# Where the third head group's query projection stands in an attention and mixture-of-experts layer

## The chip, the cores and the metric

The program runs on the eight cores of one Trainium2 chip. No core talks to another: each computes 256 of the 2048 tokens of the output. The time of a run is that of its slowest core, in microseconds (us) on the device. Engines are named as in the profile: PE (TensorE, matmuls), PEld (its weight loads), DVE (VectorE), ACT (ScalarE), POOL (GpSimd), and SP (SyncE), which here only starts DMAs.

## What is computed

The layer is causal attention with 16 heads of 64 that share one set of keys, which are also the values, followed by a mixture of experts; both are wrapped in a layer norm and a residual. Cut to what matters here:

```python
q   = (x @ Wq).reshape(b, n, 16, 64).transpose(0, 2, 1, 3) * scale
kv  = concat([null_kv, x @ Wkv])              # one head of keys = values
sim = where(causal_mask, -max, einsum('bhid,bjd->bhij', q, kv))
attn = softmax(sim)                           # row maximum, exp, row sum
out = einsum('bhij,bjd->bhid', attn, kv) @ Wout
x   = x + layernorm(out)
x   = x + layernorm(moe(layernorm(x)))        # 8 experts, top 2, one shared
```

Here x is (2, 1024, 128); a core has 256 queries of one batch row and all 1024 keys of it.

## The kernel before

The 16 heads are worked off in four **quads** of four heads, q = 0 to 3. A quad goes through these stages:

- *queries(q)* on PE: six matmuls (L779) project the quad's queries into one bank of `misc`. They are numbers split into a high and a low part: ACT rounds the high half out of the bank into `q_split` (`high_queries`, L579, two instructions), then DVE subtracts and writes the low half (`low_queries`, L1177, two instructions).
- *maxima*: 14 units (`maximum_unit`, L794 on PE; `maxima`, L1188 with a mask or L1192 without, on DVE) give each row's largest score. After the last one DVE takes the maximum over the parts (`whole_maxima`, `m_all`, L1199), PE turns it (`turn_maxima`, "mt", L802), and DVE spreads the result into rows of `q_hi` (`spread_rows`, L1213, two instructions, "the marks" of the change's title). They ride along as extra rows of the low half of the next matmul, so that its scores come out with the maximum taken off.
- *steps*: blocks of scores. `score(s)` on PE (L837 with the high part, L841 with the low part, L865 the mask, L869 to L871 the edge), exp on ACT (L662, L669, L674), sums on POOL (L419), and `weigh(s)` on PE (L893, L900), which multiplies with the values. Quad 0 has steps 0 to 5, quads 1 and 2 five each (6 to 10 and 11 to 15), quad 3 six.
- *denominators* ("den", L808) and their use on DVE.

The maxima of quad q+1, and the queries of quad q+2, are made while quad q runs its steps. A table says behind which step ("position") of a quad each such piece stands: FIRST_FILL for quad 0 and FILL for the others. On PE, in the turn of position p, `score` of the next step comes first, then the first two pieces of the table's row, then `weigh` of this step, then the rest of the row. At a quad's last position all the pieces come before the next quad's first score. ACT takes `high_queries` one step behind the table's position, after that step's exp. DVE takes the same list in its own order. The work of all engines is in program order; nothing moves at run time.

Other names on which the order rests: the pieces share three banks of `misc` in turn (MB = 3): a piece may start when the piece three before it has been read out (L1188 or L1192 for a unit of maxima, L1177 for queries). The first unit of quad 2's maxima needs both low halves of quad 2's queries. `score(6)`, the first of quad 1, needs the marks for its low part. ACT's queue also holds `sel` (a copy of a constant of 72 x 1792, L685) behind step 5, and the rounding of the experts' weights (`wu_hi`, L584). DVE's queue holds two reductions, `w_sum` (L1314) and `x_sum` (L1316), at the start of quad 1. SP moves the high half of the queries into `q_hi` by a DMA for quads 1 to 3 (L430), between its loads of `w_up` (L456). POOL also splits `w_up` (`wu_lo`, L480), of which it can start one when ACT has rounded the high half.

Of the kernel before, what the change touches and what calls it, by code (L numbers as in the profile page):

```python
# [61 lines left out]
def sandwich_layer(nc, x_own, x_keys, wq, wide_f, wide_b, wout, w_up, sw2, w2, select, out):  # L62
# [24 lines left out]
    PIECES = pieces_of_hidden(E, HID, SHID)  # L87
    NPC = len(PIECES)
    SHARED = [i for i, (_, _, gate) in enumerate(PIECES) if gate is None]
    gated = {i: n for n, i in enumerate(i for i in range(NPC) if i not in SHARED)}  # L90
    GATES = select.shape[1]
# [26 lines left out]
    def total(parts):  # L118
        return sum(QH * (t1 - t0) for _, t0, t1 in parts)
# [43 lines left out]


    MB = 3
    FIRST_FILL = {1: ["max"] * 3, 2: ["max"] * 5, 3: ["max"] * 5 + ["q"], 4: ["max"] * 1, 5: ["mt"]}

    WARM = (24, 3, 3, 8)
    FILL = {0: ["max"] * 4, 1: ["max"] * 4 + ["q"], 2: ["max"] * 5, 3: ["max", "den", "mt"], 4: []}
# [1 line left out]
    def fill_of(q):  # L171
        if q == QUADS - 1:
            return {0: [("den", q - 1, 0)]}
        made, count = {}, 0
        for pos, kinds in (FILL if q else FIRST_FILL).items():
            made[pos] = []
            for kind in kinds:
                if kind == "den":
                    if q > 0:
                        made[pos].append(("den", q - 1, 0))  # L180
                elif kind == "q":
                    if q + 2 < QUADS:
                        made[pos].append(("q", q + 2, 0))
                else:
                    made[pos].append((kind, q + 1, count if kind == "max" else 1))
                    count += kind == "max"
        assert count == U
        return made
# [21 lines left out]
    with ExitStack() as ctx:  # L210
# [63 lines left out]
        keys_pieces = keys_both[:].rearrange("p i n -> p (i n)")[:, 0:2 * N].rearrange("p (i d) -> p i d", d=D)  # L274
        BEHIND = min(NPC - 1, early_pieces.shape[1] - NPC)
        assert BEHIND + keys_pieces.shape[1] >= NPC and all(rows == P for _, rows, _ in PIECES[:-1])

        def down_low_part(i0, i1):
# [875 lines left out]
        def _(dve):  # L1154
            links = [0]

            def link(ins):

                links[0] += 1
                ins.then_inc(vec, 1)  # L1160
                dve.wait_ge(vec, links[0])
# [10 lines left out]
            def low_queries(q):  # L1172
                bank = pairs_of(query_bank(q))
                for odd in range(2):
                    part = queries_of(q_split, q, odd)
                    dve.wait_ge(q_high, 2 * q + odd + 1)
                    dve.tensor_tensor(part[DH:P], bank[odd * DH:(odd + 1) * DH], part[0:DH].bitcast(F32),  # L1177
                                      ALU.subtract).then_inc(q_low, 1)

            def maxima(q, i):  # L1180
                g, _, n, slot, masked = units[i]
                dve.wait_ge(unit_filled, U * q + i + 1)
                if i == 0 and q:

                    dve.wait_ge(m_ready, q + 1)
                part, bank = m_part[:, g, slot:slot + 1], misc[:, use_no["max", q, i] % MB, 0:n]
                if masked:
                    dve.tensor_tensor_reduce(out=bank, in0=bank, in1=maskn[:, 3 * P + 2 - n:], scale=1.0,  # L1188
                                             scalar=LOWEST, op0=ALU.add, op1=ALU.max, accum_out=part
                                             ).then_inc(unit_max, 1)  # L1190
                else:
                    dve.tensor_reduce(part, bank, AX_X, ALU.max).then_inc(unit_max, 1)  # L1192

            def whole_maxima(q, groups=slice(0, KB), n=U):
                dve.wait_ge(unit_max, U * q + n)
                if q or groups.start:

                    dve.wait_ge(mt_filled, q + 1 if q else 1)
                dve.tensor_reduce(m_all[:, groups], m_part[:, groups, :], AX_X, ALU.max).then_inc(m_ready, 1)  # L1199

            def spread_rows(q, half):

                turned_max = misc[DH:DH + KB, use_no["mt", q, half if q == 0 else 1] % MB, 0:P]
                dve.wait_ge(mt_filled, half + 1 if q == 0 else q + 2)
                if q >= 2:

                    dve.wait_ge(scores_ready, start[q - 1])
                if q < 2 and half == 0:

                    dve.wait_ge(rows_cleared, 1)  # L1210
                rows = q_hi[DH:DH + KB, q % 2, :].rearrange("p (g n) -> p g n", g=KB)
                groups = slice(half * KB // 2, (half + 1) * KB // 2)
                dve.tensor_tensor(rows[:, groups, :], turned_max.unsqueeze(1).broadcast_to([KB, KB // 2, P]),  # L1213
                                  delta_sb[DH:DH + KB, groups].unsqueeze(2).broadcast_to([KB, KB // 2, P]), ALU.mult
                                  ).then_inc(rows_ready, 1)
# [24 lines left out]
            def normalize_quad(q):  # L1240
                normalize(q, misc[:, use_no["den", q, 0] % MB, :], slice(0, HALF), slice(2 * q, 2 * q + 2),
                          slice(0, TOK), o_sb[:, q % 2, :], True)
# [67 lines left out]
            for q in range(QUADS - 1):  # L1310
                if q == 1:

                    dve.wait_ge(wout_loaded, 16)
                    link(dve.tensor_reduce(w_sum[:], wout_sb[:], AX_X, ALU.add))  # L1314
                    dve.wait_ge(own_loaded, 16)
                    dve.tensor_reduce(x_sum[:], x_sb[:], AX_X, ALU.add).then_inc(x_summed, 1)  # L1316
                    dve.wait_ge(x_summed, 1)
                work = [use for pos, made in sorted(fill_of(q).items()) for use in made]
                for use in [use for use in work if use[0] == "den"]:

                    work.remove(use)
                    work.append(use)
                for kind, of, i in work:
                    if kind == "q":
                        low_queries(of)
                    elif kind == "max":
                        maxima(of, i)
                        if i == U - 1:
                            whole_maxima(of)
                    elif kind == "mt":  # L1330
                        for half in range(2):
                            spread_rows(of, half)
                    elif kind == "den":
                        normalize_quad(of)
# [167 lines left out]
```

## Time and profile before

| | us |
|---|---|
| median of 3 runs | 129.35 (129.09 to 129.54) |
| the profiled execution | 130.24 |
| span of its slowest core, core 2 | 128.4 |
| spans of all cores | 124.8 to 128.4 |
| PE, DVE, POOL, ACT busy on core 2 | 116.6, 90.9, 79.9, 77.4 |

The span runs from the first to the last instruction of a core; the profiled execution's own time is 1.84 us longer. Rows give the start and the busy time of an instruction or of several merged ones ("x3"), and in brackets how long the engine sat idle before and whose event ended that. Ends of matmuls are modelled and overlap with the next one's start, so stretches on PE are best measured from start to start. Quad 0's steps lie at about 22 to 42 us of core 2, those of quad 1 at 40 to 58.

### The profile page before, as it was taken

What the parts mean: (1) busy time and instruction counts of PE and PEld (TensorE: products, weight loads), DVE (VectorE), ACT (ScalarE), POOL (GpSimd) and SP (SyncE); (2) the same over time, 40 slices, a digit from 0 to 9 for tenths busy, and PEclk for the clock granted to TensorE, in tenths of its full rate; (3) what the DMA queues carried; (4) which work ended last, traced back from release to release, by engine and by line L of the source; (5) the groups of instructions that cost most, each with busy time, mean ns of one, the idle gap of its engine ahead of it and who ended that gap; (6) DMA issues with size and microseconds to landing.
All of it is one profiled execution on the core that took longest, in us unless ns stands there. A gap on an engine that the chain in (4) does not pass through costs nothing.

```text
span 128.4 us, 2343 instructions; the slowest of 8 cores (124.8 to 128.4 us)
## 1 busy us (share of the span) xinstructions
PE 116.6 (91%) x788; PEld 83.7 (65%) x788; DVE 90.9 (71%) x251; ACT 77.4 (60%) x166; POOL 79.9 (62%) x82
## 2 busy tenths in 40 slices
PE   6966999999887999999999999999989999999970
PEld 2324846677563676546654566779479999988950
DVE  5539278877878476875656995766548588999923
ACT  4017497756366848215866335065759799965581
POOL 6003574098998489991889809239190599957800
PEclk9999599999999999999999999999999999999999
DMA  3889999827204160030000000000000000000001
GB/s 75 145 251 276 202 229 316 239 37 226 82 0 120 20 190 0 0 84 0 0 5 0 0 0 0 8 0 0 0 5 0 0 0 0 5 3 0 0 0 41
DMA packets 6703, 8.21 MB, mean 64 GB/s; under 512 B 412, under 2 KB 5596, under 8 KB 6692
## 3 DMA queue, kind: packets, MB, share of 16 engines
q1 hardware_dynamic: 6692, 8.07, 25.0%
q8 instruction: 6, 0.10, 0.3%
q14 instruction: 5, 0.04, 0.1%
HBM read 7.15 MB, written 0.13 MB: 57 GB/s over the span
## 4 chain that ended last, share of the span: by engine, by line
PE 58%; POOL 11%; DVE 10%; issue 7%; DMA 5%; ACT 4%; POOLq 1%; SPq 1%; DVEq 0%
POOL probs L545 11%; PE o_ps L893 11%; PE misc L794 8%; PE scores L841 7%; PE scores L837 6%; DMA xk_sb<-x_keys 5%; PE scores L1098 4%; PE misc L893 3%; PE misc L808 2%; DVE misc L1188 2%; PE misc L779 2%; DVE q_hi L1213 2%; PE misc L941 2%; PE scores L865 2%; PE scores L950 1%
## 5 line engine op out<-in xcount | busy, mean ns | idle before, releaser
L419 POOL TENSOR_TENSOR psums<-psums,probs 128x512 f32<-128x512 f32 (+6 forms) x27 | 29.9, 1106 | 11.1 <-ACT probs L669 5.0
L669 ACT ACTIVATE probs<-scores 128x512 f32<-128x512 f32 (+3 forms) x20 | 15.2, 767 | 13.2 <-PE scores L865 7.3
L545 POOL TENSOR_TENSOR probs<-probs,comb_wide 128x256 f32<-128x256 f32 x22 | 18.5, 872 | 6.6 <-ACT comb_wide L740 4.5
L1188 DVE CUSTOM_DVE_ANT_0 misc<-misc,wideb_sb 128x258 f32<-128x258 f32 (+2 forms) x32 | 14.6, 470 | 9.5 <-PE misc L794 9.4
L480 POOL TENSOR_TENSOR wu_lo<-wu_raw,wu_hi 128x752 fp32r<-128x752 f32 x8 | 14.3, 1787 | 3.4 <-ACT wu_hi L584 3.4
L837 PE MATMUL scores<-q_split,keys_both 128*128 128x512 f32 (+3 forms) x48 | 15.9, 363 | 0.0
L841 PE MATMUL scores<-q_hi,keys_both 128*128 128x512 f32 (+3 forms) x48 | 15.1, 354 | 0.7 <-DVE q_hi L1213 0.6
L1404 DVE TENSOR_TENSOR q_split<-probs,q_hi 128x256 fp32r<-128x256 f32 (+1 forms) x24 | 14.9, 642 | 1.2 <-ACT q_hi L728 1.2
L1192 DVE TENSOR_REDUCE m_part<-misc 128x1 f32<-128x384 f32 (+2 forms) x24 | 12.9, 552 | 0.8 <-PE misc L794 0.7
L794 PE MATMUL misc<-keys_both,q_split 128*128 128x258 f32 (+5 forms) x42 | 11.6, 361 | 0.6 <-DVE m_part L1188 0.6
L893 PE MATMUL o_ps<-probs,v_sb 128*64 128x256 f32 (+6 forms) x108 | 12.0, 352 | 0.0
L728 ACT ACTIVATE q_hi<-probs 128x256 fp32r<-128x256 f32 (+1 forms) x24 | 9.6, 417 | 3.0 <-POOL probs L545 3.0
L662 ACT ACTIVATE psums<-scores 128x512 f32<-128x512 f32 (+1 forms) x6 | 4.4, 740 | 11.1 <-PE scores L865 7.2
L841 PEld LDWEIGHTS scores<-q_hi,keys_both 128*128 128x128 f32 x48 | 8.9, 188 | 3.0 <-issue 1.6
L1098 PE MATMUL scores<-xo_hi,wu_hi 128*128 128x256 f32 (+1 forms) x46 | 9.6, 290 | 0.8 <-DVE probs L1398 0.4
L1398 DVE TENSOR_TENSOR probs<-xk_sb,scores 128x256 f32<-128x256 f32 (+1 forms) x23 | 9.2, 410 | 1.4 <-ACT xk_sb L717 1.4
L837 PEld LDWEIGHTS scores<-q_split,keys_both 128*128 128x128 f32 x48 | 8.6, 188 | 1.9 <-issue 0.8
L893 PEld LDWEIGHTS o_ps<-probs,v_sb 128*64 128x64 f32 x108 | 6.5, 136 | 4.7 <-issue 2.9
L794 PEld LDWEIGHTS misc<-keys_both,q_split 128*128 128x128 f32 x42 | 6.6, 189 | 4.3 <-issue 2.4
L950 PE MATMUL misc<-key_scale 128*128 128x512 bf16 x27 | 8.5, 482 | 1.0 <-POOL eps_sb L469 1.0
L717 ACT ACTIVATE xk_sb<-scores 128x256 f32<-128x256 f32 (+1 forms) x23 | 8.6, 381 | 1.1 <-DVE probs L1398 0.8
L1098 PE MATMUL scores<-xo_hi,wu_lo 128*128 128x256 f32 (+1 forms) x46 | 9.1, 279 | 0.0
(195 smaller groups left out, 263.6 us busy)
## 6 DMA issues: line engine op xcount, KB each, us to landing
wu_raw<-w_up SPq DMA_DIRECT2D x8, 376.0 KB, 6.2
q_hi<-q_split SPq DMA_DIRECT2D x3, 256.0 KB, 4.8
wout_sb<-wout SPq DMA_DIRECT2D x1, 512.0 KB, 9.9
heads_out<-select SPq DMA_DIRECT2D x1, 504.0 KB
psums<-wq SPq DMA_DIRECT2D x1, 384.0 KB, 7.1
xk_sb<-x_keys SPq DMA_DIRECT2D x2, 128.0 KB, 3.0
xk_sb<-x_keys SPq DMA_DIRECT2D x1, 256.0 KB, 6.8
wideb_sb<-wide_b SPq DMA_DIRECT2D x1, 168.5 KB, 6.5
```

What stands on the lines that cost most here:

```text
L419: eng.tensor_tensor(acc, acc, probs[:, step_no[s] % NPB, off:off + w], ALU.add).then_inc(summed, 1)
L480: pool.tensor_tensor(wu_lo[:, :, chunk(c)], wu_raw[:, c % NRAW, :, :], wu_hi[:, :, chunk(c)].bitcast(F32), ALU.subtract).then_inc(up_low, 1)
L545: pool.tensor_tensor(hidden[0:rows, i % NH, :], hidden[0:rows, i % NH, :], comb_wide[0:rows, gate, :], ALU.mult).then_inc(scaled, 1)
L669: done = act.activation(probs[:, step_no[s] % NPB, 0:total(parts) - first], step_cols(s)[:, first:total(parts)], ACT.Exp)
L794: mm = pe.matmul(bank[:, 0:n], queries_now[:, g * P:(g + 1) * P], k_hi[:, c0:c0 + n], start=True, stop=True)
L837: pe.matmul(dst, k_hi[:, kb * P:(kb + 1) * P], q_split[:, q % QB, cols], start=first, stop=False, skip_group_check=True)
L841: return pe.matmul(dst, k_lo[:, kb * P:(kb + 1) * P], q_hi[:, par, cols], start=False, stop=True, skip_group_check=True)
L893: mm = pe.matmul(bank[odd * DH:(odd + 1) * DH, dst], v_sb[:, kb, :], parity_of(src, odd), start=kb == 0 and (t0 == 0 or q == QUADS - 1), s ...
L1098: mm = pe.matmul(up_bank(i)[0:rows, m, :], weights[:, m, c0:c0 + rows], tokens[:], start=m == 0 and weights is wu_hi and tokens is xo_hi, ...
L1188: dve.tensor_tensor_reduce(out=bank, in0=bank, in1=maskn[:, 3 * P + 2 - n:], scale=1.0, scalar=LOWEST, op0=ALU.add, op1=ALU.max, accum_out ...
L1192: dve.tensor_reduce(part, bank, AX_X, ALU.max).then_inc(unit_max, 1)
L1404: dve.tensor_tensor(hidden_lo[0:rows, i % NHS, :], hidden[0:rows, i % NH, :], hidden_hi[0:rows, i % NHS, :].bitcast(F32), ALU.subtract).th ...
```

## The change

Quad 2's query projection leaves position 3 of quad 0, where it was the last of six pieces, and goes to position 4, behind the 14th and last unit of quad 1's maxima. On DVE the low halves of these queries, which stood ahead of that unit, go to the end of quad 0's list, behind the marks for quad 1.

```diff
-    FIRST_FILL = {1: ["max"] * 3, 2: ["max"] * 5, 3: ["max"] * 5 + ["q"], 4: ["max"] * 1, 5: ["mt"]}
+    FIRST_FILL = {1: ["max"] * 3, 2: ["max"] * 5, 3: ["max"] * 5, 4: ["max"] * 1 + ["q"], 5: ["mt"]}
...
-                for use in [use for use in work if use[0] == "den"]:
+                for use in [use for use in work if use[0] == ("den" if q else "q")]:
 
                     work.remove(use)
                     work.append(use)
```

The second edit changes quad 0 alone: its list has no "den", and the other quads' lists are sorted as before.

On PE the six matmuls stood between three units of maxima (rows "128x386" and "128x384 x2") and `score(5)`:

```order
 L794 MATMUL misc<-keys_both,q_split 128x386
 L794 MATMUL misc<-keys_both,q_split 128x384 x2
-L779 MATMUL misc<-early 128x256 x6
 L837 MATMUL scores<-q_split,keys_both 128x384
 L841 MATMUL scores<-q_hi,keys_both 128x384
```

They leave this place, and stand one position on, between the last unit of the maxima ("128x258") and `weigh(4)`:

```order
 L871 MATMUL scores<-wideb_sb 8x32
 L794 MATMUL misc<-keys_both,q_split 128x258
+L779 MATMUL misc<-early 128x256 x6
 L893 MATMUL o_ps<-probs,v_sb 64x256 x2
 L893 MATMUL o_ps<-probs,v_sb 64x128 x2
```

So `score(5)` and the last unit now come six matmuls earlier, and `weigh(4)` and what follows stand where they stood. On DVE, in the same stretch (the first rows are the last units of the maxima, the last two open quad 1):

```order
 L1188 ISA m_part 128x1
 L1192 TENSOR_REDUCE m_part<-misc 128x1 x2
-L1177 TENSOR_TENSOR q_split<-misc,q_split 64x2x8x32 x2
 L1188 ISA misc,m_part<-misc,wideb_sb 128x258
 L1188 ISA m_part 128x1
 L1199 TENSOR_REDUCE m_all<-m_part 128x8
 L1213 TENSOR_TENSOR q_hi<-misc,wide_sb 8x512 x2
+L1177 TENSOR_TENSOR q_split<-misc,q_split 64x2x8x32 x2
 L1314 TENSOR_REDUCE w_sum<-wout_sb 128x8
 L1316 TENSOR_REDUCE x_sum<-x_sb 128x2
```

The low halves now follow the marks and precede `w_sum`. On ACT, around the exp of steps 4 (128x768) and 5 (128x512):

```order
 L669 ACTIVATE probs<-scores 128x768
-L579 ACTIVATE q_split<-misc 64x2x8x32 x2
 L584 ACTIVATE wu_hi<-wu_raw 128x2x376
 L669 ACTIVATE probs<-scores 128x512
 L674 ACTIVATE probs_edge<-scores 8x32
+L579 ACTIVATE q_split<-misc 64x2x8x32 x2
 L685 ACTIVATE sel<-heads_out 72x1792
```

The high halves leave the place ahead of the experts' weights and of step 5's exp, and stand between that step's edge and the copy of `sel`. POOL's and SP's instructions are in the order they had.

## Rows read from the trace of the kernel before

**Rows 1.** The page of the slowest core: its head.
```profile
span 128.4 us, 2343 instructions; the slowest of 8 cores (124.8 to 128.4 us)
...
PE   116.6 (91%) x788; PEld 83.7 (65%) x788; DVE 90.9 (71%) x251; ACT 77.4 (60%) x166; POOL 79.9 (62%) x82
```

**Rows 2.** Chain of waits, core 2, end of quad 0: start us, us, what.
```profile
36.25 0.60 ACT q_split L579
...
38.89 0.19 DVE m_all L1199
```

**Rows 3.** Timeline of PE, core 2: start us, us, instruction, [idle before <-what ended it].
```profile
34.06 0.79 PE L794 MATMUL misc<-keys_both,q_split 128*128 128x386 f32 x3
35.23 0.99 PE L779 MATMUL misc<-early 128*128 128x256 f32 x6 [0.37 <-DVE m_part L1188]
36.05 0.34 PE L837 MATMUL scores<-q_split,keys_both 128*128 128x384 f32 x1
...
36.96 0.38 PE L794 MATMUL misc<-keys_both,q_split 128*128 128x258 f32 x1
37.27 0.87 PE L893 MATMUL o_ps<-probs,v_sb 128*64 128x256 f32 x8
39.12 0.39 PE L802 MATMUL misc<-wide_sb,m_all 128*8 128x128 f32 x2 [0.98 <-DVE m_all L1199]
...
43.39 0.47 PE L794 MATMUL misc<-keys_both,q_split 128*128 128x130 f32 x2
...
44.81 0.56 PE L794 MATMUL misc<-keys_both,q_split 128*128 128x386 f32 x2
```

**Rows 4.** Timeline of PE, core 0, the same place.
```profile
36.26 0.39 PE L802 MATMUL misc<-wide_sb,m_all 128*8 128x128 f32 x2 [0.98 <-DVE m_all L1199]
```

**Rows 5.** Timeline of PE, core 2, a quad later: three units, then a score.
```profile
52.03 0.80 PE L794 MATMUL misc<-keys_both,q_split 128*128 128x386 f32 x3
52.66 0.39 PE L837 MATMUL scores<-q_split,keys_both 128*128 128x512 f32 x1
```

**Rows 6.** Timeline of DVE, core 2.
```profile
35.03 1.01 DVE L1192 TENSOR_REDUCE m_part<-misc 128x1 f32<-128x384 f32 x2
36.88 1.41 DVE L1177 TENSOR_TENSOR q_split<-misc,q_split 64x512 fp32r<-64x512 f32 x2 [0.83 <-ACT q_split L579]
38.31 0.43 DVE L1188 CUSTOM_DVE_ANT_0 misc<-misc,wideb_sb 128x258 f32<-128x258 f32 x1
...
39.55 1.29 DVE L1213 TENSOR_TENSOR q_hi<-misc,wide_sb 8x512 fp32r<-8x512 f32 x2 [0.48 <-PE misc L802]
40.87 1.22 DVE L1314 TENSOR_REDUCE w_sum<-wout_sb 128x8 f32<-128x1024 f32 x1
42.12 0.42 DVE L1316 TENSOR_REDUCE x_sum<-x_sb 128x2 f32<-128x256 f32 x1
43.83 0.30 DVE L1188 CUSTOM_DVE_ANT_0 misc<-misc,wideb_sb 128x130 f32<-128x130 f32 x1 [1.29 <-PE misc L794]
```

**Rows 7.** Timeline of ACT, core 2.
```profile
37.37 0.82 ACT L584 ACTIVATE wu_hi<-wu_raw 128x752 fp32r<-128x752 f32 x1
...
38.78 1.69 ACT L685 ACTIVATE sel<-heads_out 72x1792 fp32r<-72x1792 f32 x1
41.50 1.03 ACT L662 ACTIVATE psums<-scores 128x1024 f32<-128x1024 f32 x1 [1.03 <-PE scores L865]
```

**Rows 8.** Timeline of POOL, core 2.
```profile
39.57 1.53 POOL L419 TENSOR_TENSOR psums<-psums,probs 128x384 f32<-128x384 f32 x2 [0.17 <-POOL psums L419]
...
41.41 1.78 POOL L480 TENSOR_TENSOR wu_lo<-wu_raw,wu_hi 128x752 fp32r<-128x752 f32 x1
45.02 2.11 POOL L419 TENSOR_TENSOR psums<-psums,probs 128x896 f32<-128x896 f32 x1 [1.83 <-ACT probs L669]
```

**Rows 9.** Timeline of SP's DMA queue, core 2.
```profile
43.86 10.24 SPq L430 DMA_DIRECT2D q_hi<-q_split  x2
```

**Rows 10.** Line L1177, core 2: durations in ns, min/median/max.
```profile
L1177 DVE TENSOR_TENSOR q_split<-misc,q_split x6: 683/689/695, 26.8 to 50.0; 64x512 fp32r<-64x512 f32 x6
```

## The prediction, made before the changed kernel was run

> **What bounds the kernel now.** I read the page of the slowest core first: PE is busy for 91% of a span of 128.4 us and no other engine for more than 71% [rows 1]. So time is to be had where PE stands still, and where the chain of waits leaves PE. I then took the chain around the change, at the end of quad 0. It leaves PE with the projection of quad 2's queries, goes to ACT (high halves, from 36.25), to DVE (low halves, then the last unit of quad 1's maxima and `m_all` at 38.89) and comes back to PE only at 39.12, with the turn of the maxima [rows 2, 3]. The reader should see that two of these links have nothing to do with quad 1: the queries of quad 2 are in the chain only because DVE's list has their low halves ahead of the last unit.
>
> Third, the timeline of PE there. It stands idle twice: 0.37 us before the projection, which wants a bank of `misc` that DVE hasn't read yet, and 0.98 us before the turn, for `m_all` [rows 3]. The 0.98 is on core 0 as well [rows 4], though core 0 is 2.9 us ahead there; I found both gaps alike on all cores where I looked, so they don't come from the slow start of core 2. From about 40 us on I found nothing on PE's way that starts at a fixed time: what PE waits for later is itself started by PE.
>
> **What the change moves on PE.** No instruction is added or removed, so the sum is where the turn's first matmul starts. Before, it is at 39.12. After, from start to start:
> - three units of maxima from 34.06; behind such a row the next score starts after 52.66 - 52.03 = 0.63 where nothing waits [rows 5], so `score(5)` starts at 34.69 and not at 36.05;
> - `score(5)`: 36.96 - 36.05 = 0.91, to 35.60;
> - the last unit: 37.27 - 36.96 = 0.31, to 35.91;
> - the projection: 36.05 - 35.23 = 0.82, to 36.73;
> - `weigh(4)`: its row is 0.87 long, to 37.60 [rows 3].
>
> If `m_all` is there by then, the turn starts at 37.60 and not at 39.12: **1.52 us earlier**. The two idle times alone add up to 1.35; the rest is overlap of a matmul's end with the next one's start, which a waiting PE loses and start-to-start times count. I take 1.52 and keep 1.35 as the lower end of this term.
>
> **Is `m_all` there?** DVE has the unit before it read at 35.03 + 1.01 = 36.04. The last unit's matmul starts at 35.60 and takes 0.38, so DVE starts on it at about 36.04. From the start of this unit to the end of `m_all` DVE needed 38.89 + 0.19 - 38.31 = 0.77 [rows 2, 6], so it ends at 36.8, with 0.7 us to spare. The bank that the last unit takes, and the one that the projection takes, belong to units that DVE has read by 35.6: the 0.37 us does not come back.
>
> **ACT.** Step 5's exp no longer stands behind the high halves; it runs from about 35.7. The projection starts at 35.91, and ACT got its result 36.25 - 35.23 = 1.02 later, so the high halves run at 36.93. The next instruction started 37.37 - 36.25 = 1.12 behind them, so `sel` starts at 38.05 and ends at 39.74. The first exp of quad 1 is wanted at 41.50 - 1.52 = 39.98 [rows 2, 7]. The cover is thin, 0.24 us, but before the change ACT was idle for 1.03 us there and it has slack again behind it; a few tenths late cost nothing. The 0.82 us of `wu_hi` goes ahead, into the time in which ACT waited for the projection.
>
> **DVE.** The marks keep their distance to the turn, so they run at 38.03 and end at about 39.35. The low halves follow: 1.43 from start to next start, to 40.78; then `w_sum` 1.25, to 42.03, and `x_sum` with its end at 42.45 [rows 6]. Who waits for that? PE's first unit of quad 2's maxima needs the low halves at 43.39 - 1.52 = 41.87 [rows 3]: 1.1 us of cover. DVE itself would start on that unit at 43.83 - 1.52 = 42.31 and is now 0.15 us late. The 1.29 us of idle time there is the cover for the 1.43 us that moved in. The next unit that wants this bank back is in the row at 44.81, and the first unit was read by about 44.1, so DVE may be some 0.6 us late before PE feels it. Cost: nothing, at most 0.15.
>
> **POOL and SP.** Their order stays. POOL's adds and its `wu_lo` end at 43.19 whatever PE does; its next add is wanted at 45.02 - 1.52 = 43.50 [rows 8], 0.3 us later. SP's move of quad 2's queries starts at 43.86, held by a load ahead of it and not by the high halves [rows 9], which are ready 6 us before. Neither moves.
>
> The rule of the Trainium skill that could speak against the new place of the low halves is in its page "SBUF — State Buffer", section "Who interferes with whom": VectorE and GpSimd share a pair of ports, and an instruction of VectorE with two SBUF inputs blocks, or is blocked by, one of GpSimd that reads SBUF, for its whole length. The low halves now fall beside POOL's adds from 39.57. But they read one operand from a bank of `misc` and one from SBUF, and for one SBUF input the page says there is no contention. By the rule for two inputs the sum would shrink to the 0.2 us of the first rival; by the rule for one it stays.
>
> Sum: 1.52 us earlier at the turn, nothing given back that I can find. The profiled execution would be 130.24 - 1.52 = 128.72. It is 0.89 above the median of the runs, and all cores carry the same two gaps, so I take the difference off the median: 129.35 - 1.52 = **127.8 us**, 1.2% less.
>
> **Rivals.**
> *Given back at the start of quad 1.* The low halves are blocked by POOL's two adds, until 39.57 + 1.53 = 41.10. Then `x_sum` ends at 41.10 + 1.43 + 1.25 + 0.42 = 44.2, 1.9 us late, of which 0.6 are covered: 1.3 lost, 0.2 gained, 129.1 us. For it: the new place is beside POOL's work without a pause. Against it: six instructions of this line, some of them beside POOL's, took 683 to 695 ns, all the same [rows 10].
> *Slower.* The same block, and `w_sum` held again behind POOL's `wu_lo` until 41.41 + 1.78 = 43.19. `x_sum` ends at 44.9, 2.6 us late, 2.0 lost: 0.5 slower than before, 129.8 us. It decides from the point at which DVE comes more than 1.52 + 0.6 = 2.1 us late to quad 2's maxima. Against it: before the change `w_sum` ran beside POOL's adds and took its 1.22 us.
> *It doesn't do what it says.* The turn is held by something else that the wait for `m_all` hides, and only the gap before the projection goes: 36.05 - 34.69 - 0.82 = 0.54 gained, 128.8 us. Against it: I know of no other wait there, and the same order a quad later turns without one.
> *The gain is lost further on*, in a wait that is not tied to PE: 129.35. POOL's 0.3 us is the thinnest cover, but nobody needs its sums for several us.
>
> **How the numbers follow.** Forecast, 1.35 to 1.52 gained in full: 0.80. Given back at quad 1: 0.06. Only the first gap: 0.05. Lost further on: 0.04. Slower: 0.05. The forecast alone, with the 0.15 of DVE and the scatter of the runs (0.2 up and 0.3 down), is 127.4 to 128.4. The range for 8 in 10 reaches a little towards the rivals: 127.3 to 128.8. A measurement of this kernel can tell about 0.3%, 0.4 us, from no change. Faster by more than that are the forecast, the first-gap case and a part of the first rival, 0.88; within it are the rest of that and the loss further on, 0.07; slower 0.05.
>
> **What would show it.** In the profile after: no idle time ahead of L779 and of L802 at the end of quad 0; L802 some 3.5 us behind the three units and not 5.06; L1177 right behind L1213 with 0.69 us each; DVE's idle time before quad 2's first unit gone from 1.29 to nothing. I am wrong if PE waits at that unit for L1177, if L1177 or L1314 stretch beside POOL, or if L802 still waits for `m_all`.

## The result, and the profile after

| | before | after |
|---|---|---|
| median | 129.70 us (129.09 to 130.96, 17 runs) | 128.09 us (127.25 to 129.22, 17 runs) |
| ratio | | 0.9877, 95% interval 0.9853 to 0.9901 |
| spans by core, profiled execution | 124.8 to 128.4 | 123.0 to 127.0 |

The kernel is faster by 1.2%, 1.3 to 1.9 us by the interval. The 129.35 us of the table ahead of the prediction was the median of the first three of the 17 runs. Ratios here leave out the runs that lie over 1.5% above the fastest of their kernel or in which one half of the chip was slower at a lower clock; of `table_only` below these are six of 12, the profiled one among them, so that the ratios say little of what a fall of the clock costs.

The timeline of PE on core 1, the slowest after, in the stretch of [rows 3] (start us, us, instruction):

```profile
34.33 0.81 PE L794 MATMUL misc<-keys_both,q_split 128*128 128x386 f32 x3
34.97 0.34 PE L837 MATMUL scores<-q_split,keys_both 128*128 128x384 f32 x1
...
35.88 0.39 PE L794 MATMUL misc<-keys_both,q_split 128*128 128x258 f32 x1
36.10 0.89 PE L779 MATMUL misc<-early 128*128 128x256 f32 x6
36.92 0.87 PE L893 MATMUL o_ps<-probs,v_sb 128*64 128x256 f32 x8
37.72 0.39 PE L802 MATMUL misc<-wide_sb,m_all 128*8 128x128 f32 x2
...
38.98 1.01 PE L841 MATMUL scores<-q_hi,keys_both 128*128 128x512 f32 x2 [0.21 <-DVE q_hi L1213]
...
41.98 0.48 PE L794 MATMUL misc<-keys_both,q_split 128*128 128x130 f32 x2
```

No bracket stands in front of L779 or L802 any more. The turn (L802) comes 37.72 - 34.33 = 3.39 us behind the three units and not 5.06 (39.12 - 34.06), so 1.67 us earlier. From start to start the two waits account for 0.53 us (the three units, 0.64 where it was 1.17 up to the projection) and 1.05 us (`weigh(4)`, 0.80 where it was 1.85 up to the turn); the other 0.09 are the last unit, 0.22 ahead of the projection where it was 0.31 ahead of `weigh(4)`. The timeline of DVE on the same core, which answers to [rows 6]:

```profile
36.30 0.43 DVE L1188 CUSTOM_DVE_ANT_0 misc<-misc,wideb_sb 128x258 f32<-128x258 f32 x1
...
36.83 0.18 DVE L1199 TENSOR_REDUCE m_all<-m_part 128x8 f32<-128x24 f32 x1
38.14 1.29 DVE L1213 TENSOR_TENSOR q_hi<-misc,wide_sb 8x512 fp32r<-8x512 f32 x2 [1.13 <-PE misc L802]
39.46 1.41 DVE L1177 TENSOR_TENSOR q_split<-misc,q_split 64x512 fp32r<-64x512 f32 x2
40.90 1.22 DVE L1314 TENSOR_REDUCE w_sum<-wout_sb 128x8 f32<-128x1024 f32 x1
42.16 0.42 DVE L1316 TENSOR_REDUCE x_sum<-x_sb 128x2 f32<-128x256 f32 x1
42.61 0.30 DVE L1188 CUSTOM_DVE_ANT_0 misc<-misc,wideb_sb 128x130 f32<-128x130 f32 x1
```

DVE now waits for PE before the marks, 1.13 us, where it waited 0.48 before and PE waited for it. The 1.29 us of idle time ahead of quad 2's first unit are filled. ACT and POOL on the same core, answering to [rows 7] and [rows 8]:

```profile
37.02 1.21 ACT L579 ACTIVATE q_split<-misc 64x512 fp32r<-64x512 f32 x2 [0.38 <-PE misc L779]
38.14 1.69 ACT L685 ACTIVATE sel<-heads_out 72x1792 fp32r<-72x1792 f32 x1
40.10 1.03 ACT L662 ACTIVATE psums<-scores 128x1024 f32<-128x1024 f32 x1 [0.27 <-PE scores L865]
```

```profile
39.63 1.54 POOL L419 TENSOR_TENSOR psums<-psums,probs 128x384 f32<-128x384 f32 x2 [0.17 <-POOL psums L419]
...
43.61 2.65 POOL L419 TENSOR_TENSOR psums<-psums,probs 128x896 f32<-128x896 f32 x2 [0.37 <-ACT probs L669]
```

Both still wait for others there, ACT 0.27 us and POOL 0.37, so neither became the bound.

**Where the time of one run goes.** The three units lie at 30.35 to 34.06 us on the cores before, and at 30.31 to 34.33 after: 4 us of difference between cores that arise ahead of the change. The runs' times scatter with that. From the three units on, though, the cores of one kernel agree within about 0.2 us, but for the half-clock cores told of below. I therefore read every experiment also as distances from the start of that row (L794 x3), on all eight cores of one profiled execution of each. "End" is the start of DVE's last L1421. us, lowest to highest of the cores:

| kernel | turn L802 | first low part L841 | quad 2's first unit | end |
|---|---|---|---|---|
| before | 5.05 to 5.06 | 6.31 to 6.32 | 9.32 to 9.33 | 92.01 to 92.15 |
| after | 3.36 to 3.39 | 4.62 to 4.65 | 7.63 to 7.65 | 90.31 to 90.46 |
| both_edits | 3.36 to 3.39 | 4.62 to 4.65 | 7.63 to 7.66 | 90.33 to 90.45 |
| list_only | 4.06 to 4.08 | 5.32 to 5.34 | 8.33 to 8.35 | 90.95 to 91.08 |
| table_only, 5 cores | 3.36 to 3.39 | 5.57 to 5.59 | 8.57 to 8.60 | 91.28 to 91.35 |
| table_only, 3 cores | 3.36 to 3.39 | 5.57 to 5.59 | 9.49 to 10.07 | 92.81 to 92.85 |
| table_again, 6 cores | 3.36 to 3.37 | 5.57 | 8.58 to 8.59 | 91.28 to 91.41 |
| table_again, 2 cores | 3.36 to 3.37 | 5.57 | 9.76 to 10.10 | 92.79 and 94.33 |
| table_warm | 3.36 to 3.37 | 5.56 to 5.57 | 8.57 to 8.59 | 91.28 to 91.40 |
| w_sum_twice | 3.36 to 3.39 | 4.62 to 4.65 | 7.63 to 7.65 | 91.01 to 91.16 |
| x_sum_twice | 3.36 to 3.37 | 4.61 to 4.63 | 7.63 to 7.64 | 90.34 to 90.45 |
| low_later | 3.36 to 3.37 | 4.62 to 4.63 | 8.28 to 8.29 | 90.99 to 91.11 |
| two_inputs | 3.36 to 3.37 | 4.61 to 4.63 | 7.63 to 7.64 | 90.51 to 90.72 |
| weigh_split | 3.36 to 3.39 | 4.61 to 4.65 | 7.63 to 7.65 | 90.19 to 90.32 |
| next_quad_too | 3.36 to 3.37 | 4.62 to 4.63 | 7.63 to 7.64 | 90.12 to 90.22 |
| both_moves | 3.36 to 3.37 | 4.62 to 4.63 | 7.63 to 7.64 | 89.67 to 89.78 |

The mean end moved from 92.06 to 90.38: of the 1.69 us at the turn, 1.68 are still there at the end. Nothing was given back on the way.

### The profile page after: what moved, and what is told of

Read it like the earlier page. It is cut to its first block, busy times and chain, and to the rows that moved or that the text cites. A ratio compares the mean times of both kernels' runs of the same rounds, so it can differ in the third digit from the quotient of the medians.

```text
span 127.0 us, 2343 instructions; the slowest of 8 cores (123.0 to 127.0 us)
## 1 busy us (share of the span) xinstructions
PE 117.0 (92%) x788; PEld 83.9 (66%) x788; DVE 91.0 (72%) x251; ACT 77.6 (61%) x166; POOL 79.9 (63%) x82
## 4 chain that ended last, share of the span: by engine, by line
PE 60%; POOL 11%; DVE 9%; issue 7%; DMA 5%; ACT 4%; POOLq 1%; SPq 1%; DVEq 0%
PE o_ps L893 11%; POOL probs L545 11%; PE misc L794 9%; PE scores L841 8%; PE scores L837 7%; DMA xk_sb<-x_keys 5%; PE scores L1098 4%; PE misc L893 3%; PE misc L808 2%; DVE q_hi L1213 2%; PE misc L779 2%; PE scores L865 2%; PE misc L941 2%; DVE misc L1188 2%; PE scores L950 1%
## 5 line engine op out<-in xcount | busy, mean ns | idle before, releaser
L837 PE MATMUL scores<-q_split,keys_both 128*128 128x512 f32 (+3 forms) x48 | 16.5, 376 | 0.0
L841 PE MATMUL scores<-q_hi,keys_both 128*128 128x512 f32 (+3 forms) x48 | 15.7, 368 | 0.7 <-DVE q_hi L1213 0.6
L794 PE MATMUL misc<-keys_both,q_split 128*128 128x258 f32 (+5 forms) x42 | 11.6, 362 | 0.6 <-DVE m_part L1188 0.6
L841 PEld LDWEIGHTS scores<-q_hi,keys_both 128*128 128x128 f32 x48 | 9.4, 200 | 3.1 <-issue 1.6
L837 PEld LDWEIGHTS scores<-q_split,keys_both 128*128 128x128 f32 x48 | 9.1, 197 | 2.0 <-issue 0.8
L950 PE MATMUL misc<-key_scale 128*128 128x512 bf16 x27 | 9.1, 508 | 1.0 <-POOL eps_sb L469 1.0
L794 PEld LDWEIGHTS misc<-keys_both,q_split 128*128 128x128 f32 x42 | 6.6, 189 | 4.3 <-issue 2.4
```

Of the source, the lines that this page charges most:

```text
L794: mm = pe.matmul(bank[:, 0:n], queries_now[:, g * P:(g + 1) * P], k_hi[:, c0:c0 + n], start=True, stop=True)
L837: pe.matmul(dst, k_hi[:, kb * P:(kb + 1) * P], q_split[:, q % QB, cols], start=first, stop=False, skip_group_check=True)
L841: return pe.matmul(dst, k_lo[:, kb * P:(kb + 1) * P], q_hi[:, par, cols], start=False, stop=True, skip_group_check=True)
```

## The experiments

### Both edits again

Edit: none, the changed kernel as it is.

> The changed kernel again, on the chip of the next three. My theory: it is faster than before by the 1.67 us by which the turn of the maxima (L802) comes earlier behind the row of three units (L794 x3): 5.06 us in the profile before, 3.39 in the one after. So a ratio of 0.987 to 0.988, and again 3.4 us in the trace. The rival, that a part of the 1.67 us is given back later and that the difference of the runs has other grounds (the slow stretch of the clock at the start differs from run to run), expects a ratio nearer to 1, 0.990 to 0.995.

Measured: ratio 0.9904, interval 0.9866 to 0.9942 (128.66 against 129.70 us), and the distances of the table, which are those of the first profile. The two intervals overlap. Counted in runs the rival's 0.990 to 0.995 can't be excluded here; counted in the trace, the whole 1.7 us are kept up to the end.

### Each edit alone

The table alone (`table_only`) leaves DVE's line as it was:

```diff
-    FIRST_FILL = {1: ["max"] * 3, 2: ["max"] * 5, 3: ["max"] * 5 + ["q"], 4: ["max"] * 1, 5: ["mt"]}
+    FIRST_FILL = {1: ["max"] * 3, 2: ["max"] * 5, 3: ["max"] * 5, 4: ["max"] * 1 + ["q"], 5: ["mt"]}
```

> Only the table is changed; DVE keeps its list in the table's order, so the low halves of quad 2's queries stand between m_all and the marks. My theory: PE's own order gives 3.4 us from the three units to the turn, as with both edits. But the marks (L1213) now wait for the low halves, which wait for ACT's high halves: these start some 2.7 us behind the three units, the low halves run at 3.3 to 4.75, and the marks at 4.8 instead of 3.8. So 0.9 to 1.0 us of the 1.67 are lost in a new wait of PE in front of the low part of score(6) (L841), and 0.7 us is gained in all: ratio 0.994 to 0.995. Rival, the table does it all and the order of DVE's list matters little: 0.987 to 0.988.

Measured: ratio 0.9961 (0.9936 to 0.9986). PE's order gives the turn at 3.4 us, as with both edits, and then PE waits in front of the low part. Timeline of PE, core 1 of this kernel:

```profile
36.81 0.39 PE L802 MATMUL misc<-wide_sb,m_all 128*8 128x128 f32 x2
...
39.02 1.01 PE L841 MATMUL scores<-q_hi,keys_both 128*128 128x512 f32 x2 [1.16 <-DVE q_hi L1213]
```

The 0.21 us there became 1.16, since the marks stand behind the low halves, which stand behind ACT's high halves (timeline of DVE, the same core):

```profile
36.74 1.41 DVE L1177 TENSOR_TENSOR q_split<-misc,q_split 64x512 fp32r<-64x512 f32 x2 [0.63 <-ACT q_split L579]
38.19 1.29 DVE L1213 TENSOR_TENSOR q_hi<-misc,wide_sb 8x512 fp32r<-8x512 f32 x2
```

The undisturbed cores gain 92.06 - 91.31 = 0.75 us at the end, as expected; the rival (the table does it all) falls. Three cores lost 1.5 us more behind that wait, which was not expected; it has a section of its own below.

The list alone (`list_only`) leaves the table:

```diff
-                for use in [use for use in work if use[0] == "den"]:
+                for use in [use for use in work if use[0] == ("den" if q else "q")]:
```

> Only DVE's list is changed; the projection stays where it was on PE. My theory: the 0.37 us ahead of the projection stays, since its bank is waited for as before; the last unit and m_all no longer wait for the low halves, so m_all ends about 4.0 us behind the start of the three units, when PE is just through weigh(4): the turn comes at 4.05 us instead of 5.06 and its wait is gone or a few hundredths. 1.0 us gained: ratio 0.992. With the table alone 0.7 us, the two apart make 1.7, as both together. Rival, the wait for m_all is only replaced by another wait (for a bank that the low halves now hold longer): 0.996 or more.

Measured: ratio 0.9894 (0.9864 to 0.9924), 92.06 - 91.04 = 1.02 us less in the trace, as expected. Timeline of PE, core 2 of this kernel:

```profile
31.71 0.99 PE L779 MATMUL misc<-early 128*128 128x256 f32 x6 [0.36 <-DVE m_part L1188]
...
34.62 0.39 PE L802 MATMUL misc<-wide_sb,m_all 128*8 128x128 f32 x2
```

The wait of 0.98 us is gone and that ahead of the projection stayed; the rival, another wait in its place, falls. So the low halves in DVE's queue made the one wait and the projection's place made the other. 1.02 and 0.75 add up to 1.77, and both edits give 1.68: the two are nearly independent.

### How much cover is there behind the low halves?

Three kernels make DVE late at the start of quad 1. `w_sum_twice`:

```diff
                     link(dve.tensor_reduce(w_sum[:], wout_sb[:], AX_X, ALU.add))
+                    link(dve.tensor_reduce(w_sum[:], wout_sb[:], AX_X, ALU.add))
```

> The changed kernel with the reduction w_sum (L1314) made twice, so 1.25 us more on DVE at the start of quad 1. It measures the cover behind the low halves. My theory: DVE is 0.19 us late to quad 2's first unit in the profile after and would be 1.44 us late here; PE first feels it at the fourth unit, which wants the first one's bank, some 0.6 us after it could be free. So PE idles there and loses 0.3 to 0.8 us by quad 1's projection (L779). Rival, the cover is much larger than 0.6 us (DVE is not what PE waits for at the start of quad 1): nothing lost.

`x_sum_twice`:

```diff
+                    link(dve.tensor_reduce(x_sum[:], x_sb[:], AX_X, ALU.add))
                     dve.tensor_reduce(x_sum[:], x_sb[:], AX_X, ALU.add).then_inc(x_summed, 1)
```

> The changed kernel with the small reduction x_sum (L1316) made twice, 0.45 us more on DVE at the same place: 0.64 us late in all, about the cover that I stated. My theory: PE loses 0.0 to 0.1 us up to quad 1's projection. Rival, the cover is used up already by the low halves: 0.45 us lost.

`low_later`:

```diff
                     dve.wait_ge(x_summed, 1)
+                    low_queries(2)
...
                     if kind == "q":
-                        low_queries(of)
+                        if q:
+                            low_queries(of)
```

> The changed kernel with the low halves of quad 2's queries one place later on DVE, behind w_sum and x_sum instead of ahead of them. My theory: they end 8.25 us behind the start of the three units; PE comes to quad 2's first unit at 7.65 and now waits 0.6 to 0.7 us for them, of which nothing comes back. Rival: the place among these three does not matter, since DVE ends all three at the same time: nothing lost.

These three, and `two_inputs` below, ran once each, on eight cores, so they are read from the trace alone. Measured, against the changed kernel's mean end of 90.38 us: 0.71 us lost with 1.25 us more on DVE, 0.01 with 0.45 us more, 0.68 with the low halves last. The two places at which PE waits, in the timeline of PE on core 2, first of `w_sum_twice`, then of `low_later`:

```profile
41.12 0.44 PE L794 MATMUL misc<-keys_both,q_split 128*128 128x386 f32 x1
42.01 0.38 PE L794 MATMUL misc<-keys_both,q_split 128*128 128x256 f32 x1 [0.44 <-DVE m_part L1188]
```

```profile
41.39 0.50 PE L794 MATMUL misc<-keys_both,q_split 128*128 128x130 f32 x2 [0.46 <-DVE q_split L1177]
```

It is the fourth unit, for the first one's bank, and the first unit, for the low halves, as expected. In the changed kernel DVE is 0.19 us late at the first unit (42.61, where 0.44 behind PE's 41.98 would be 42.42). With 1.25 us more it is 1.44 late and 0.71 is lost: the cover is 1.44 - 0.71 = 0.73 us, and with 0.64 us late nothing is lost. All three rivals fall. The place of the low halves matters: two steps later in DVE's list would have cost 0.68 of the 1.68 us.

### Does POOL block DVE there?

`two_inputs` adds, behind the marks of quad 0's list:

```diff
+                        if q == 0:
+                            dve.wait_ge(wout_loaded, 16)
+                            link(dve.tensor_tensor(den_t[:], wout_sb[:, 0:4, :].rearrange("p a n -> p (a n)"),
+                                                   wout_sb[:, 4:8, :].rearrange("p a n -> p (a n)"), ALU.add))
```

> The changed kernel with one more DVE instruction between the marks and the low halves: a sum of two SBUF operands of 128x512 into den_t, which nobody reads. It lies beside POOL's adds, as the low halves do. By the Trainium skill, SBUF - State Buffer, section Who interferes with whom, it shares a read interface with POOL because it has two SBUF inputs, so it or a POOL add beside it is held up for up to the other's length: it takes more than the 0.69 us of the same form elsewhere (L1237), up to 1.8, or POOL's adds stretch by 0.7. The low halves (one SBUF input) keep their 0.69 us each. Rival, the number of SBUF inputs does not matter: all keep their durations. In either case low halves and what follows come that much later, as in the run with w_sum twice.

Measured: on three cores DVE's new instruction took 0.69 us and POOL's two adds 1.90 instead of the 1.54 that they take on all cores of the changed kernel; on the other five it took 0.79 to 0.82 and the adds 1.78. Timelines of DVE and of POOL, core 7, one of the three:

```profile
39.14 0.69 DVE L1335 TENSOR_TENSOR den_t<-wout_sb 128x512 f32<-128x512 f32 x1
39.86 1.41 DVE L1177 TENSOR_TENSOR q_split<-misc,q_split 64x512 fp32r<-64x512 f32 x2
```

```profile
39.32 1.90 POOL L419 TENSOR_TENSOR psums<-psums,probs 128x384 f32<-128x384 f32 x2 [0.17 <-POOL psums L419]
```

So a DVE instruction with two SBUF inputs and POOL's adds do cost each other time. On all eight cores it began ahead of these two adds. On the three it lay beside them for 0.50 us (39.14 + 0.69 - 39.32 = 0.51 on core 7), and they took 0.36 us longer; on the five it lay beside them for 0.38 us, and they took 0.24 longer. On those five it had begun 0.24 to 0.26 us before POOL's row ahead of the adds was over, and took 0.10 to 0.13 us longer itself. Each time the price is the overlap less some 0.14 us. The 0.7 us of the expectation would have needed an overlap over the instruction's whole length.

With one SBUF input, as the low halves have, both engines keep their times: L1177 is at 1.41 for its two with the new instruction and without, and beside it the adds of the changed kernel are at 1.54. That agrees with the page "SBUF — State Buffer" of the Trainium skill (section "Who interferes with whom") in which pairs of instructions contend. The rival, that the number of inputs does not matter, falls as far as these two forms go; they differ in their partitions too, 64 against 128, but `w_sum`, with 128 partitions and one SBUF input, keeps its 1.22 us and leaves POOL's `wu_lo` beside it at 1.77 (1.78 to 1.81 elsewhere in the kernel). So the prediction's rival in which POOL's adds block the low halves has no mechanism here.

The end came 0.23 us later, 0.16 on the three cores and 0.28 on the five. That tests the cover once more: DVE was 0.19 + 0.72 = 0.91 us late on the three and 0.19 + 0.84 = 1.03 on the five, which with 0.73 covered makes 0.18 and 0.30.

### Is more to be had in the same way?

PE still stands idle 0.29 us in each of quads 1 and 2 of the changed kernel, for a bank (timeline of PE, core 2 of it):

```profile
43.84 0.45 PE L794 MATMUL misc<-keys_both,q_split 128*128 128x384 f32 x1 [0.29 <-DVE m_part L1188]
...
60.37 0.44 PE L794 MATMUL misc<-keys_both,q_split 128*128 128x384 f32 x1 [0.29 <-DVE m_part L1188]
```

`weigh_split` changes one table, which says which steps' `weigh` stand at which position of quads 1 and 2:

```diff
-    WEIGH_AT = [(0,), (), (1, 2), (), (3, 4)]
+    WEIGH_AT = [(0,), (1,), (2,), (), (3, 4)]
```

> The changed kernel, and in quads 1 and 2 one weigh (L893 x4) moves from position 2 to position 1, between the second and the third unit of that position. In the profile after, PE stands idle 0.29 us there in each of the two quads, for a bank that DVE has not read (L794 before L779), as it stood 0.37 us in quad 0 before. My theory: PE loses at such a wait 0.15 us more than the idle time shows, as 0.37 us of idle time were worth 0.54; so this gives 0.3 to 0.9 us more, a ratio to before of 0.980 to 0.985. Rival: DVE is what sets the pace there, and the wait comes back at the next units of the same quad; then no more than 0.1 us, 0.987 to 0.988.

Measured: ratio 0.9876 (0.9834 to 0.9918); 90.38 - 90.23 = 0.15 us less than the changed kernel in the trace. The two waits of 0.29 are gone, and one new one stands at a later unit of quad 1 (timeline of PE, core 2):

```profile
50.17 0.44 PE L794 MATMUL misc<-keys_both,q_split 128*128 128x384 f32 x1 [0.17 <-DVE m_part L1192]
```

The expectation, 0.3 to 0.9 us, was too high, and the rival's 0.1 was nearer. `next_quad_too` makes in quad 1 what the change made in quad 0:

```diff
-    FILL = {0: ["max"] * 4, 1: ["max"] * 4 + ["q"], 2: ["max"] * 5, 3: ["max", "den", "mt"], 4: []}
+    FILL = {0: ["max"] * 4, 1: ["max"] * 4, 2: ["max"] * 5, 3: ["max", "q", "den", "mt"], 4: []}
...
-                for use in [use for use in work if use[0] == ("den" if q else "q")]:
+                for use in sorted((use for use in work if use[0] in ("den", "q")), reverse=True):
```

> The changed kernel with only the second of the two moves: quad 3's projection and low halves later, in the same way as quad 2's. The first of the two waits of 0.29 us stands ahead of a unit and not ahead of the projection, so my theory is that it stays, and that little is gained: 0.0 to 0.2 us from the three units to the end. Rival, the projection is what makes the units wait, as in quad 0: 0.4 us or more.

Measured: ratio 0.9883 (0.9845 to 0.9920), 0.21 us less than the changed kernel in the trace, at the upper end of what was expected (0.0 to 0.2); both waits of 0.29 us stayed. The trace shows the gain next to the projection's old place and its new one (core 2, from start to start): behind the unit that waits, the next matmul comes after 0.28 us where it was 0.42 ahead of the projection, and the last unit takes 0.22 ahead of the projection where it took 0.32. `both_moves` has the edits of both:

> The changed kernel with weigh_split's move, and the same change made once more in quad 1: quad 3's queries are projected behind the last unit of quad 2's maxima, with their low halves behind the marks, ahead of the denominators' use on DVE. With weigh_split alone the trace showed the two 0.29 us gone but a new wait of 0.17 us at the ninth unit in quad 1, because DVE was late behind quad 3's low halves, and 0.16 us gained from the three units to the end (90.22 against 90.38 us). My theory: with the low halves out of the way DVE keeps up and the 0.17 us go too; 0.3 to 0.6 us less than the changed kernel in the trace from the three units of quad 0 to the end, ratio to before 0.983 to 0.986. Rival: the low halves, now between the marks and the denominators' use, make DVE late at quad 3's first maxima, with some 0.2 us of idle time there less than they need, and PE gives it back: no more than 0.2 us less.

Measured: ratio 0.9829 (0.9787 to 0.9871), 128.22 us against 130.52, and 90.38 - 89.71 = 0.67 us less than the changed kernel in the trace: more than the 0.3 to 0.6 expected, and more than the 0.15 and the 0.21 of the two apart. The waits fit that: the two of 0.29 us, which `next_quad_too` left, are gone, and so is the one of 0.17 that `weigh_split` left. It is the fastest of the kernels here by the trace; by the times of the runs its interval still touches that of the changed kernel. From the three units to the end of quad 3, no wait of PE for a bank of `misc` is left; the 0.21 us ahead of the low part (L841), for the marks, stayed in each quad. Timeline of DVE, core 2, with the low halves of quad 3 (L1177) in their new place:

```profile
49.66 1.29 DVE L1213 TENSOR_TENSOR q_hi<-misc,wide_sb 8x512 fp32r<-8x512 f32 x2 [1.33 <-PE misc L802]
50.99 1.41 DVE L1177 TENSOR_TENSOR q_split<-misc,q_split 64x512 fp32r<-64x512 f32 x2
52.43 0.72 DVE L1221 STREAM_TRANSPOSE den_t<-misc 128x512 f32<-128x512 f32 x1
...
54.82 0.29 DVE L1188 CUSTOM_DVE_ANT_0 misc<-misc,wideb_sb 128x130 f32<-128x130 f32 x1
```

DVE's idle time ahead of quad 3's first unit is used up, as it was in quad 0, and the rival's late DVE stays without effect, within the cover that was measured above.

### The clock behind a long wait

In `table_only` three of eight cores were 1.5 us late behind the wait of 1.16 us. The stretches of core 0 of this kernel (after the stretch's length come PE, PEld, DVE, ACT and POOL busy, the granted clock of PE, the share and rate of DMA):

```profile
33.00:36.00 3.00, 2.00 (x14) 0.90 (x13) 2.26 (x6) 2.71 (x3) 2.85 (x3) 1.00 0.19 29
36.00:38.00 2.00, 1.80 (x11) 1.14 (x11) 1.94 (x4) 0.78 (x2) 1.74 (x4) 0.83 0.41 149
38.00:40.00 2.00, 2.00 (x12) 1.65 (x11) 0.33 (x1) 0.90 (x2) 1.71 (x1) 0.50 0.00 0
40.00:42.00 2.00, 2.00 (x12) 1.15 (x10) 0.74 (x4) 1.09 (x2) 0.00 (x0) 0.82 0.39 74
42.00:44.00 2.00, 2.00 (x15) 1.71 (x13) 0.98 (x4) 0.90 (x2) 1.69 (x1) 1.00 0.73 260
```

PE idled for 1.0 of the first 3 us, came back at full clock at 36.16, and was at half of it, 1.2 GHz instead of 2.4, from about 37.3 to 40.7, with work the whole time. Two kernels tell an accident from a cause. `table_again` is the same kernel, and `table_warm` fills the wait with matmuls that nobody uses:

```diff
+                    if s == start[1]:
+                        keep_warm(4, misc[:, use_no["max", 2, 0] % MB, :])
                     if q == 0:
                         pe.wait_ge(kv_low, 1 if pos == 0 else 2)
```

> The kernel with the table changed alone, once more, as the control of table_warm. My theory: the fall of the clock behind the 1.16 us wait comes back on one to five of the eight cores, and costs each 1.5 us. Rival: it was an accident of that one execution, and no core shows it.

> The kernel with the table changed alone, and four matmuls without use (bf16, 512 columns, into the free bank of misc) in PE's wait between the high and the low part of score(6). With the table alone PE stood idle for 1.16 us there, and on three of eight cores the granted clock was at 0.5 for some 3.4 us behind that wait, which cost these cores 1.5 us more. My theory: the idle time is what let the clock fall. With the wait filled, no core shows a clock under 1.00 between 34 and 60 us; all cores take the same 91.3 us from the three units to the end, as the five undisturbed ones did. Rival: the clock fell for another reason (it falls on some cores in the first 30 us of all kernels here), and some cores show it again.

Measured: `table_again` has it on two cores, once for 1.5 us and once for 3.0 (ratio 0.9958, 0.9919 to 0.9997); over both traces the half clock began 1.1 to 2.0 us behind the end of the wait. `table_warm` has it on none: the wait is down to 0.28 us of idle time, the clock is 1.00 between 34 and 60 us on every core, and the ends are those of the undisturbed cores, 91.28 to 91.40 (ratio 0.9967, 0.9925 to 1.0008). Timeline of PE, core 0:

```profile
36.95 1.04 PE L952 MATMUL misc<-key_scale 128*128 128x512 bf16 x4
38.26 1.01 PE L841 MATMUL scores<-q_hi,keys_both 128*128 128x512 f32 x2 [0.28 <-DVE q_hi L1215]
```

So five of 16 cores with the wait of 1.16 us, none of eight with it filled, and none of the 88 cores of the other eleven traces. Their longest waits from 34 us on were shorter: 0.98 us on the eight cores of the kernel before, at most 0.50 on the other 80. That speaks for the wait as the cause. With five in 16, none of eight has a chance of some 5% by luck alone, and the cores of one execution need not be independent, so it is well supported and not certain; nothing here shows why it struck five cores and spared eleven. In the first 25 us the clock falls on some cores of every kernel here, and that was not looked into. The page "TensorE: Matmul & The Clock Gate" of the Trainium skill (section "What's actually happening") has the clock throttled by default and released by activity; the direction seen here agrees, lower behind idle time and full with the wait filled. In the runs' times the filled wait made no difference that can be told (0.9967 against 0.9958).

## Why the prediction was right, and where it missed

Forecast were 127.8 us, 127.3 to 128.8, and 1.52 us less; measured were 128.09 us and a ratio that stands for 1.6 us.

- *What bounds.* Right: two links of the chain had nothing to do with quad 1. `list_only` took out the one and left the other.
- *The sum on PE.* 3.54 us were forecast from the three units to the turn, 3.39 measured (core 1). Three units 0.64 (forecast 0.63), `score(5)` 0.91 (0.91), projection 0.82 (0.82). Two terms were mis-sized. The last unit took 0.22 and not 0.31: ahead of the projection the next matmul starts sooner than ahead of `weigh`. And `weigh(4)` took 0.80 and not 0.87, its busy time with the overlap at its end; the prediction goes from start to start and there used an end.
- *`m_all` in time.* Forecast 0.7 us to spare. It ended at 37.01, PE came at 37.72.
- *ACT, POOL, SP.* Forecast slack 0.24 us on ACT and 0.3 on POOL; measured idle 0.27 and 0.37. ACT's queue with `sel` in it was the thinnest cover, not POOL's as the rivals have it, and held. SP's move of the queries stayed where it was, 9.6 to 9.8 us behind the three units (9.80 before).
- *DVE.* Forecast 0.15 us late with 0.6 covered; measured 0.19 late and 0.73 covered.
- *Nothing given back.* Right to a few hundredths: 1.69 at the turn, 1.68 at the end.
- *The rivals.* Given back through blocking by POOL: L1177 has 683/690/696 ns after (shortest, median, longest), beside POOL's adds at their 1.54 us; `two_inputs` shows what a form that does contend looks like. Slower: did not come, for the same reason. Only the first gap: `list_only` and `table_only` show each gap to be real. The prediction put the first gap at 0.54 us; the first edit adds 1.68 - 1.02 = 0.66 to the second, the last unit's 0.09 among it.
- *The median.* 127.8 was taken off a median of three runs, 129.35, which 17 runs put at 129.70. That made the forecast time 0.35 us too low; the gain, forecast some 0.17 too small against the trace, took back a part of it, so the forecast came as near as 0.3 us in part by luck.
- What I did not see: the half-done version of the change has a worse failure than a wait. A wait of 1.16 us ahead of L841 can cost 1.5 us more in clock. The change did not show it on any of its 16 cores in two traces, and its waits are shorter.

## What to carry to other kernels

When the chain of waits passes through an engine's queue, look at which instructions in it the waiting side needs at all; one that it doesn't need can go behind, into idle time that a later row shows, and the move is free as long as it is shorter than that idle time plus the cover behind it (here 1.29 + 0.73 us for 1.43 us of work), and as long as the moved work's own reader still gets it in time (here two steps later would have cost 0.68 us). Size such a move by start-to-start times in an unhindered place of the same kernel, since an idle time on PE understates what the wait costs (0.37 and 0.98 us idle were 0.53 and 1.05 from start to start). And if the start of a kernel scatters by several us from core to core, measure from a row behind it: here the means over eight cores told apart a few hundredths of a microsecond, where the intervals of the runs' times are 0.3 us and more to either side.

## What was new about the hardware

- A wait of 1.16 us on PE at full clock was followed, 1.1 to 2.0 us after it ended, by a stretch at half clock on five of 16 cores, at 1.5 us each (3.0 once). Waits of 0.98 us were not, on eight cores, nor waits of up to 0.50 us on 80.
- A DVE add with two SBUF inputs and POOL's adds cost each other their overlap less some 0.14 us: 0.36 us on POOL at 0.50 of overlap, 0.24 at 0.38, and 0.10 to 0.13 on DVE at 0.24 to 0.26.
